# Six layers of windowed attention: one exponential per head with the maximum as its bias, in place of a shift by matmul and one exponential of all heads

### What does this kernel compute?

```python
def local_attention(q, k, v):                       # windows of 32 tokens
    bq = q.reshape(b, h, nw, w, d)
    bk2, bv2 = look(k), look(v)                     # each window with the one before it: 64 keys
    sim = jnp.einsum('bhwie,bhwje->bhwij', bq, bk2) * QK_SCALE
    sim = jnp.where(mask, -jnp.finfo(sim.dtype).max, sim)
    attn = jax.nn.softmax(sim, -1)
    out = jnp.einsum('bhwij,bhwje->bhwie', attn, bv2)
    ...
for i in range(DEPTH):                              # DEPTH = 6, 16 heads of 64
    x = attn_layer(shift_tokens(x), Wqkv[i], q_scale[i], k_scale[i], Wo[i]) + x
    x = ffn_layer(shift_tokens(x), ln_g[i], ln_b[i], W1[i], b1[i], W2[i], b2[i]) + x
```

### What was edited?

The turned maxima, their copy by ScalarE and the two matmuls that add them to PS are gone. ScalarE runs 16 exponentials of 64 columns for each tile, each with its head's negated maximum as the bias operand and with the sum of its results written from the accumulator. VectorE's sum of the weights is gone, its reciprocal stays. On the TensorE and on ScalarE the turning of k for tile t+1 now stands ahead of the turning of the weights of tile t, and the first half of the v projection and its copy follow it directly.

```diff
--- before.py
+++ after.py
@@ -1101,7 +1101,6 @@
         rope = sb("rope", [128, 4, TPS, DH])
         identb = sb("identb", [128, 128], BF16)
         mask = sb("mask", [128, 2, CH], BF16)
-        pick = sb("pick", [32, 2, PAIRS], F32R)
 
         xs = sb("xs", [128, L])
         xhi = sb("xhi", [128, 2, L], F32R)
@@ -1115,8 +1114,7 @@
         un = sb("un", [128, 2 * HEADS])
         qt = sb("qt", [128, PAIRS, TILE])
         kt = sb("kt", [128, PAIRS, WIN + L])
-        nmx = sb("nmx", [128, 128])
-        mt = sb("mt", [32, TILE], F32R)
+        nmx = sb("nmx", [128, 2 * PAIRS])
         pw = sb("pw", [128, 2, PAIRS, 2 * WIN])
         pt = sb("pt", [128, 2, 4, TILE])
         rs = sb("rs", [128, 2, PAIRS])
@@ -1135,7 +1133,6 @@
 
         const_loaded = sem("tr_const_loaded")
         zeroed = sem("tr_zeroed")
-        pick_ready = sem("tr_pick_ready")
         wo_loaded = sem("tr_wo_loaded")
         qks_loaded = sem("tr_qks_loaded")
         mlp_loaded = sem("tr_mlp_loaded")
@@ -1160,10 +1157,7 @@
         turned = sem("tr_turned")
         score_done = sem("tr_score_done")
         max_done = sem("tr_max_done")
-        mt_ready = sem("tr_mt_ready")
-        shift_done = sem("tr_shift_done")
         exp_done = sem("tr_exp_done")
-        rsum_done = sem("tr_rsum_done")
         rr_ready = sem("tr_rr_ready")
         pt_ready = sem("tr_pt_ready")
         pv_done = sem("tr_pv_done")
@@ -1191,7 +1185,7 @@
         PT = [ps[:, 4 * CH:5 * CH], ps[:, 5 * CH:6 * CH]]
         PK = [ps[:, 6 * CH:7 * CH], ps[:, 7 * CH:8 * CH]]
         MLP_LOADS = 16 * 6
-        CONST_LOADS = 16 * 4
+        CONST_LOADS = 16 * 3
 
         def is_tile(n):
             return 0 <= n < NT
@@ -1210,16 +1204,14 @@
 
         turns, use = [], {}
         for t in range(FIRST_PERIOD, PERIODS):
-            if is_tile(t):
-                turns.append(("max", t))
             if is_tile(t - 2):
                 turns += [("on", t - 2, 0), ("on", t - 2, 1)]
             if job(t, 5) is not None:
                 turns.append(("out", job(t, 5)))
+            if is_tile(t + 1):
+                turns += [("qk", t + 1, 0), ("qk", t + 1, 1)]
             if is_tile(t):
                 turns += [("pt", t, 0), ("pt", t, 1)]
-            if is_tile(t + 1):
-                turns += [("qk", t + 1, 0), ("qk", t + 1, 1)]
             if job(t, 4) is not None:
                 turns += [("gate", job(t, 4), 0), ("val", job(t, 4), 0)]
             if is_tile(t + 1):
@@ -1252,8 +1244,6 @@
                 pe.wait_ge(gelu_done, HT * m + i + 1)
             elif what == "val":
                 pe.wait_ge(hid_ready, HT * m + i + 1)
-            elif what == "max":
-                pe.wait_ge(mt_ready, m + 1)
             elif what == "pt":
                 pe.wait_ge(pt_ready, 2 * m + i + 1)
             elif what == "on":
@@ -1341,7 +1331,6 @@
                 sp.dma_start(base[:, :, :, :], w["c_xpos"]).then_inc(const_loaded, 16)
                 sp.dma_start(identb[:, :], w["c_identb"]).then_inc(const_loaded, 16)
                 sp.dma_start(mask[:, :, :], w["c_mask"]).then_inc(const_loaded, 16)
-                sp.dma_start(hb[0:32, 0, 0:2 * PAIRS], w["c_pick"]).then_inc(const_loaded, 16)
                 load_mlp(0)
                 sp.wait_ge(zeroed, 2)
                 for t in range(FIRST_PERIOD, PERIODS):
@@ -1501,22 +1490,6 @@
                                     start=False, stop=(hp == PAIRS - 1), skip_group_check=True)
                     last.then_inc(score_done, 1)
 
-                def turn_max(n):
-                    emptied(pe, ("max", n))
-                    pe.wait_ge(max_done, 2 * n + 2)
-                    nc.tensor.transpose(bank(("max", n))[:, 0:128], nmx[:, :], ident[:, :]).then_inc(turn_done, 1)
-
-                def shift(n):
-
-                    pe.wait_ge(mt_ready, n + 1)
-                    if n == 0:
-                        pe.wait_ge(pick_ready, 1)
-                    for e in range(2):
-                        last = nc.tensor.matmul(PS[e], mt[:, :],
-                                                pick[:, e, :].unsqueeze(2).broadcast_to([32, PAIRS, 2 * WIN]), start=False, stop=True,
-                                                skip_group_check=True)
-                    last.then_inc(shift_done, 1)
-
                 def weights_across(n, e):
                     emptied(pe, ("pt", n, e))
                     if e == 0:
@@ -1605,13 +1578,9 @@
                     if is_tile(t + 2):
                         project(t + 2, 0)
                         project(t + 2, 1)
-                    if is_tile(t):
-                        turn_max(t)
                     if is_tile(t - 2):
                         turn_result(t - 2, 0)
                         turn_result(t - 2, 1)
-                    if is_tile(t):
-                        shift(t)
                     if is_tile(t + 2):
                         project(t + 2, 2)
                         project(t + 2, 3)
@@ -1619,16 +1588,17 @@
                         mlp_output(job(t, 5))
                     if is_tile(t - 1):
                         weigh(t - 1)
+                    if is_tile(t + 1):
+                        turn_qk(t + 1, 0)
+                        turn_qk(t + 1, 1)
                     if is_tile(t):
                         weights_across(t, 0)
                         weights_across(t, 1)
                     if is_tile(t + 1):
-                        turn_qk(t + 1, 0)
-                        turn_qk(t + 1, 1)
+                        project_v(t + 1, 0)
                     if job(t, 4) is not None:
                         hidden(job(t, 4), 0)
                     if is_tile(t + 1):
-                        project_v(t + 1, 0)
                         turn_qk(t + 1, 2)
                         turn_qk(t + 1, 3)
                     if job(t, 4) is not None:
@@ -1688,17 +1658,15 @@
 
                 def maximum(n):
                     dve.wait_ge(score_done, n + 1)
-                    if n:
-                        dve.wait_ge(turn_done, use[("max", n - 1)] + 1)
                     for e in range(2):
                         nc.vector.tensor_reduce(nmx[:, e * PAIRS:(e + 1) * PAIRS],
                                                 PS[e].rearrange("p (h j) -> p h j", j=2 * WIN),
                                                 AX.X, ALU.max, negate=True).then_inc(max_done, 1)
 
-                def sum_weights(n):
+                def invert_sums(n):
                     dve.wait_ge(exp_done, n + 1)
-                    nc.vector.tensor_reduce(rs[:, :, :], pw[:, :, :, :], AX.X, ALU.add).then_inc(rsum_done, 1)
-                    dve.wait_ge(rsum_done, n + 1)
+                    if n:
+                        dve.wait_ge(on_ready, 2 * n)
                     nc.vector.reciprocal(rr[:, :, :], rs[:, :, :]).then_inc(rr_ready, 1)
 
                 def normalize(n, f):
@@ -1751,8 +1719,7 @@
                                                    ALU.add).then_inc(x_ready, 1)
 
                 nc.vector.memset(xs[64:128, 0:1], 0.0)
-                nc.vector.memset(xf[64:128, 0:1], 0.0)
-                nc.vector.memset(nmx[:, :], 0.0).then_inc(zeroed, 1)
+                nc.vector.memset(xf[64:128, 0:1], 0.0).then_inc(zeroed, 1)
                 dve.wait_ge(zeroed, 2)
                 for t in range(FIRST_PERIOD, PERIODS):
                     if is_tile(t):
@@ -1781,7 +1748,7 @@
                     if job(t, 4) is not None:
                         gated(job(t, 4), 1)
                     if is_tile(t):
-                        sum_weights(t)
+                        invert_sums(t)
                     if job(t, 4) is not None:
                         gated(job(t, 4), 2)
                     if job(t, 2) is not None:
@@ -1805,19 +1772,18 @@
                         act.wait_ge(v2_loaded, v2_count[n])
                     nc.scalar.activation(tv[:, n % 2, i * CH:(i + 1) * CH], PK[i], ACT.Copy).then_inc(v_read, 1)
 
-                def copy_max(n):
-                    act.wait_ge(turn_done, use[("max", n)] + 1)
-                    if n:
-                        act.wait_ge(shift_done, n)
-                    nc.scalar.activation(mt[:, :], bank(("max", n))[0:32, 0:TILE], ACT.Copy).then_inc(mt_ready, 1)
-
                 def exponentials(n):
-                    act.wait_ge(shift_done, n + 1)
+
                     if n:
                         act.wait_ge(turn_done, use[("pt", n - 1, 1)] + 1)
-                        act.wait_ge(rsum_done, n)
-                    nc.scalar.activation(pw[:, :, :, :].rearrange("p e h j -> p (e h j)"), ps[:, 0:2 * CH],
-                                         ACT.Exp).then_inc(exp_done, 1)
+                        act.wait_ge(rr_ready, n)
+                    for e in range(2):
+                        act.wait_ge(max_done, 2 * n + e + 1)
+                        for h in range(PAIRS):
+                            last = nc.scalar.activation(pw[:, e, h, :], PS[e][:, h * 2 * WIN:(h + 1) * 2 * WIN],
```

(22 more changed lines are left out.)

### What does the profiler show before the change?

The page is one execution under the profiler, slowest core; times in us unless marked ns, Lnnn a source line. Parts: engine busy times, 40 slices in busy tenths (PEclk is TensorE's granted clock), DMA queues, the critical chain, the costliest instruction groups (busy, mean ns, idle before and its releaser), DMA issues. The chain is left out here.

```text
span 4451.3 us, 161745 instructions
## 1 busy us (share of the span) xinstructions
PE 3982.7 (89%) x69962; PEld 2703.1 (61%) x70154; DVE 3161.9 (71%) x4790; ACT 2691.3 (60%) x4870; POOL 2434.7 (55%) x2168
## 2 busy tenths in 40 slices
PE   7789999999999999999999999999999994588887
PEld 5567666666766676666667666766666662122223
DVE  5577777777777777777777777777777765477755
ACT  5456666666666666666666666666666653266655
POOL 3476566666666666666666666666665651211105
PEclk9899999999999999999999999999999997599978
DMA  1123222232223322223222232322222220211100
GB/s 45 35 72 82 65 64 65 70 90 67 68 61 77 79 74 65 64 70 84 70 67 69 66 87 62 76 60 73 68 66 65 66 70 29 36 30 25 27 9 24
DMA packets 163974, 271.58 MB, mean 61 GB/s; under 512 B 40260, under 2 KB 49476, under 8 KB 162244
## 3 DMA queue, kind: packets, MB, share of 16 engines
q1 hardware_dynamic: 163272, 261.26, 23.8%
HBM read 23.84 MB, written 4.19 MB: 6 GB/s over the span
## 5 line engine op out<-in xcount | busy, mean ns | idle before, releaser
L1390 POOL TENSOR_TENSOR tr_qm<-tr_qm,tr_qn 128x1024 f32<-128x1024 f32 x384 | 910.6, 2378 | 377.8 <-DVE tr_qn L1677 375.8
L1800 ACT ACTIVATE tr_sqr<-ps 128x512 f32<-128x512 f32 x768 | 458.1, 597 | 603.2 <-PE ps L1455 570.5
L1384 POOL TENSOR_TENSOR tr_qm<-tr_qm,tr_rn 128x1024 f32<-128x1024 f32 x384 | 723.4, 1906 | 15.1
L1455 PE MATMUL ps<-tr_whi,tr_xhi 128*128 128x512 f32 x1152 | 559.9, 486 | 27.6 <-POOL tr_xlo L1399 14.6
L1674 DVE TENSOR_TENSOR tr_qm<-ps,tr_rope 128x512 f32<-128x512 f32 x768 | 524.3, 683 | 40.0 <-ACT tr_sqr L1800 33.7
L1677 DVE TENSOR_TENSOR tr_qn<-ps,tr_rope 128x512 f32<-128x512 f32 x768 | 522.0, 680 | 0.0
L1558 PE MATMUL ps<-ident,tr_qm 128*128 128x128 f32 x3072 | 432.5, 281 | 56.1 <-ACT tr_pt L1826 47.9
L1694 DVE TENSOR_REDUCE tr_nmx<-ps 128x8 f32<-128x512 f32 x384 | 247.4, 686 | 325.7 <-PE ps L1497 325.7
L1826 ACT ACTIVATE tr_pt<-ps 128x512 f32<-128x512 f32 x384 | 209.4, 595 | 428.8 <-PE ps L1525 428.8
L1685 DVE TENSOR_REDUCE tr_ss<-tr_sqr 128x16 f32<-128x1024 f32 x384 | 463.6, 1207 | 0.0
L1455 PE MATMUL ps<-tr_wlo,tr_xhi 128*128 128x512 f32 x1152 | 459.6, 399 | 0.3 <-issue 0.3
(11 more groups left out here) (242 smaller groups left out, 8162.2 us busy)
## 6 DMA issues: line engine op xcount, KB each, us to landing
tr_v<-tr_tv SPq DMA_DIRECT2D x1152, 128.0 KB
tr_v<-tr_tv SPq DMA_DIRECT2D x672, 64.0 KB
tr_wraw<-in_tr_wqkv SPq DMA_DIRECT2D x6, 1536.0 KB
tr_xs<-xa SPq DMA_DIRECT2D x48, 128.0 KB, 2.5
tr_xf<-xa SPq DMA_DIRECT2D x48, 128.0 KB, 2.3
tr_xs<-xa SPq DMA_DIRECT2D x48, 127.8 KB, 3.0
tr_xf<-xa SPq DMA_DIRECT2D x48, 127.8 KB, 2.3
sm_qs<-sm_hi SPq DMA_DIRECT2D x64, 64.0 KB
```

What stands on the lines that cost most here:

```text
L1384: nc.gpsimd.tensor_tensor(x, x, rn[:, n % 2, i, :].unsqueeze(2).broadcast_to([128, HEADS, DH]), ALU.mult).then_inc(scaled, 1)
L1390: nc.gpsimd.tensor_tensor(x, x, qn[:, 2 * i:2 * i + 2, :], ALU.add).then_inc(add_done, 1)
L1455: last = nc.tensor.matmul(out, x[:, par, tokens], wt[:, col:col + CH], start=(k == 0), stop=(k == 2))
L1800: nc.scalar.activation(sqr[:, i, :], PK[i % 2], ACT.Square).then_inc(sq_done, 1)
```

### How fast was the old version?

| | |
|---|---|
| time, median of 3 | 4449.71 us (4449.33 to 4450.36) |
| the profiled execution | 4453.36 us, its span 4451.3 us |
| PE (TensorE matmul) busy | 3982.7 us, 89% |
| DVE (VectorE) busy | 3161.9 us, 71% |
| ACT (ScalarE) busy | 2691.3 us, 60% |
| POOL (GpSimd) busy | 2434.7 us, 55% |
| granted TensorE clock, mean | 0.958 |

### What happened to the run time?

The kernel now needs 9.6% more time.

The changed kernel takes 4880.66 us (median of 4, 4854.02 to 4888.73) against 4449.52: a ratio of 1.0958, 95% interval 1.0923 to 1.0994, or 431 us more, 2.25 us for each of the 192 tiles. The profiled execution is the fastest of the four (4854.02 us). It has a span of 4852.0 us, 400.7 more than before, and a mean granted TensorE clock of 0.933 (0.958 before).

What follows compares the result with a forecast made beforehand. ScalarE's chain was to set the period in place of the TensorE: +6.6 - 1.03 - 0.25 - 0.9 - 2.25 = +2.2 us a tile, times 192 about +420 us, so 4870 us, range 4610 to 5190.

Steps and rivals of the forecast that it cites:

- The main cause: In each tile, ScalarE's 16 exponentials stand in its order ahead of q's squares and the copies: +6.6 us a tile.
- The price of a head: On ScalarE, one exponential with bias (about 0.34 us) plus its accumulator read (about 0.25), less overlap: taken as 0.41 us.
- the read is an operation of its own: On ScalarE, reading the accumulator out should be a separate operation after each exponential, about 0.25 us.
- The credits: Savings a tile set against the exponentials: 1.03 us old exponential, 0.25 copy, 0.9 sooner start, 2.25 filled wait.
- ScalarE's wait ahead of the weights' copies: ScalarE's idle time before copying the turned weights, 2.25 us a tile, was to be filled by the exponentials.
- the two rows of the removed matmuls: TensorE matmuls of 0.30 and 0.69 us taken out between maxima and exponential, about 0.9 us of its path per tile.
- Turning k ahead of the weights only lets that wait begin later: The new order of turns was to do no more than delay the start of ScalarE's wait before the weights' copies.
- The strongest rival: Accumulator read nearly free: 0.24 us a head, 3.9 a tile, sum -0.5 a tile, about 4350 us; chance of faster 0.07.

### Why the time came out as predicted, though several terms of the sum were wrong

The prediction gave 4870 us and the kernel takes 4880.66. The direction and the main cause were right. That the number is within 11 us is luck: the errors of its terms cancelled, and one cost was missing from it.

**The main cause, as predicted: 16 small exponentials make ScalarE's in-order block of each tile 4.87 us long instead of 1.03, and what stands behind it sets the period.** VectorE waits for the squares of q (16.2 us before, 214.7 after, in 2000 us of the layers) and the TensorE for the copies of k (117.0 us). ScalarE is not busy all the time; it is a loop through the three engines that grew. With a single exponential in the changed kernel (no maximum subtracted, sums by VectorE) it takes 4475 us instead of 4881; with only the order of turns changed in the kernel before, 4448 against 4449; with only the softmax changed, 4777. The exponentials are the cause, and not the order by itself.

**The price of a head was too high.** The prediction took 0.41 us for an exponential with a bias and its accumulator read, with 0.39 as the least. The trace has 0.29 from head to head. The prediction had the overlap of neighbours from two copies of 512 columns, 0.10 us, and applied it to short operations, which overlap more: exponentials of 0.33 us start every 0.20 us when nothing is between them. So it came to 6.6 us a tile where the block is 4.87. The Trainium skill, ScalarE: Activation LUTs, section "What ACT_TABLE_LOAD costs", gives an ACTIVATE with a bias pointer as about 280 ns and 0.833 ns a column, and an overlap of about 93 ns between neighbours. The length agrees with the trace (an estimate of 333 ns by it, 0.33 us at the start of the block), the spacing doesn't: 240 ns by that rule, 0.20 us measured, and the measurement decides.

**That the read is an operation of its own was right, and it decides the size of the loss.** At 0.09 us each the 16 reads take 1.48 us a tile. Without them, and with VectorE's sum back, the kernel takes 4541 us: the reads cost 340 of the 431 us, the exponentials with their bias only the other 92. Three lengths of the block show how the price rises. From 1.05 us (a single exponential) to 3.39 (16 with a bias, +2.34) the time rises by 66 us, 0.34 us a tile; from 3.39 to 4.87 (the reads, +1.48) by 340 us, 1.77 us a tile. A part of these 340 is the clock, told of below: when useless matmuls have taken that away, the kernel with the reads takes 4747 us, 205 more than the one without, 1.07 us a tile (that one has 17 half-clock stretches itself). So there was slack for most of the first part and for little of the second.

**The credits were too large.** The prediction counted 0.9 us a tile for the removed matmuls and 2.25 for ScalarE's wait ahead of the weights' copies. The changed kernel's ScalarE is busy for 3.41 us more a tile (654.2 us / 192, against 5.3 in the sum) and idle for 1.32 less (253.5 / 192, against 3.15): +2.09 in the profiled execution where the sum had +2.2. The two sides missed by 1.9 and 1.8 us, and these errors cancel. The exponentials start 0.64 to 0.68 us sooner in the tile than before, with the dropped copy of the maxima in it, where the sum took 0.9 and 0.25 (the two rows of the removed matmuls add up to 0.99). On the TensorE the removed matmuls won 0.17 to 0.25 us on the way to the weighing, because the third and fourth projection then wait for VectorE to empty their banks, 148 us in all in the kernel with the single exponential (12 before); they had filled a wait. Of the 2.25 us a part came back ahead of the copies of k, where ScalarE waits for the TensorE 77.9 us in place of 21.8.

**The clock was missing.** Made to wait for ScalarE, by itself or through VectorE (2.67 us for a copy of k in one tile), the TensorE was granted its lower level, 1.2 of 2.4 GHz, in 94 stretches of the layers against 9, and ran its next projection and turns at that. Tiles with such a stretch are 1.1 to 1.6 us longer than tiles of their kind without. Five useless matmuls a tile ahead of the weighing took the changed kernel to 4747 us, 134 us less, with 7 stretches left; the same five cost the kernel before 173 us. With them the tiles' median periods are, within 0.02 us, those of the changed kernel's tiles without such a stretch. So the waits cost about 134 us through the clock, 0.7 us a tile, and more if the added matmuls cost anything themselves. The Trainium skill, TensorE: Matmul & The Clock Gate, section "HAM oscillation — how this bites in real kernels", describes a loss of this kind, with waits for transfers in place of waits for ScalarE. The trace agrees with it in kind.

**"Turning k ahead of the weights only lets that wait begin later" was too mild.** Beside the long exponentials the order costs 104 us (4881 against 4777), mostly in the tiles with the MLP's hidden layer, where the turned weights wait for the copy of k and that for the MLP's affine step: 22.79 us a tile against 21.18. Some of that is the clock's: without a half-clock stretch these tiles take 22.14 against 21.13.

**The strongest rival, faster by an accumulator read that is nearly free, was wrong even on its own terms.** With no reads at all the block is 3.39 us, shorter than the 3.9 of that rival, and the kernel is still 2.1% slower than before: the credits that would have carried it to 4350 us were mostly not there.

### What carries over to other kernels?

Cutting one wide ScalarE operation into many narrow ones is priced by start-to-start spacing: here 0.20 us for 64 columns with a bias and 0.09 us more for an accumulator read, 16 times 0.29 against 1.03 for the 1024 columns at once. Before crediting matmuls that a change removes, look for the wait that they fill: if the next matmul needs a bank that another engine is still emptying, the time mostly turns into that wait. And when a change makes the TensorE wait, add the clock it loses, which a few useless matmuls in the wait can price and give back.

### What did the runs show of the hardware that I had not expected?

- An accumulator read adds 0.09 us to the spacing of ScalarE's exponentials, though its own record lasts 0.22 to 0.33 us; without the reads the exponentials start every 0.20 us while each lasts 0.33 to 0.45.
- More work on the TensorE made the changed kernel faster: 5 matmuls of 128x512 a tile, 134 us less, the half-clock stretches down from 94 to 7.
